# Gated delta layer plus two more blocks: the front's last steps reordered, and four transposes moved one block later

### What is the reference?

```python
q = silu(_dconv(x @ Wq, cqw, cqb)); k = silu(_dconv(x @ Wk, ...)) * DK ** -0.5; v = silu(_dconv(x @ Wv, ...))
a = sigmoid(x @ Wa + ba); beta = sigmoid(x @ Wb + bb)
def step(S, ins):
    qt, kt, vt, at, bt = ins
    err = einsum('bhvk,bhk->bhv', S, kt) - vt
    Sn = at[..., None] * S - bt[..., None, None] * err[..., None] * kt[:, :, None, :]
    return (Sn, einsum('bhvk,bhk->bhv', Sn, qt))
...
x = x + attn(layernorm(x)); x = x + cross_attn(layernorm(x), ctx); x = x + mixture(x)
```

### What was edited?

On POOL the decay steps and the gram masks are put between other units. The SiLU products of the last two units (22 and 23) are cut at token 32: the first 32 tokens of both, then `inverse(0)`, then the 480 others. On ACT the first chunk's `decay_ends` and its two `later_gram` come after the sigmoids in the program, not ahead of them. On DVE `build_dots(0)` moves from ahead of the last pair of units to a place between the first and the second tap of that pair. On PE the eight transposes of `turn_back` are four in a chunk's second block (`i == 1`) and four in its third (`i == 2`). The work is the same.

```diff
--- before.py
+++ after.py
@@ -669,20 +669,36 @@
                 pool.wait_ge(sigmoid_ready, u + 1)
                 nc.gpsimd.tensor_tensor(out=dst, in0=acc[:, u % 4], in1=sig[:, u % 2], op=ALU.mult).then_inc(silu_ready, 1)
 
-            for u in range(3 * H):
+            def first_values(u):
+                pool.wait_ge(sigmoid_ready, u + 1)
+                nc.gpsimd.tensor_tensor(out=VO[:, UNITS[u][0], 0:CH], in0=acc[:, u % 4, 0:CH], in1=sig[:, u % 2, 0:CH],
+                                        op=ALU.mult).then_inc(silu_ready, 1)
+
+            def later_values(u):
+                me.did(nc.gpsimd.tensor_tensor(out=VO[:, UNITS[u][0], CH:L], in0=acc[:, u % 4, CH:L], in1=sig[:, u % 2, CH:L],
+                                               op=ALU.mult))
+
+            for u in range(3 * H - 2):
                 times_sigmoid(u)
                 if u == 15:
                     pool.wait_ge(decay_ready, H)
                     pool.wait_ge(decay_ones_ready, 2 * HALF)
-                if 15 <= u < 15 + HALF + 2:
-                    work_out_decays(nc.gpsimd, me, 0, (u - 14,))
-                if u == 19:
+                    work_out_decays(nc.gpsimd, me, 0, (1, 2))
+                if u in (16, 17):
+                    work_out_decays(nc.gpsimd, me, 0, (u - 13,))
+                if u == 18:
                     pool.wait_ge(pickers_ready, C // 2)
                     own_gram(0)
+                if u == 19:
+                    work_out_decays(nc.gpsimd, me, 0, (HALF + 1,))
+                    own_gram(1)
                 if u == 20:
-                    own_gram(1)
-                if u == 22:
-                    inverse(0)
+                    work_out_decays(nc.gpsimd, me, 0, (HALF + 2,))
+            for u in (3 * H - 2, 3 * H - 1):
+                first_values(u)
+            inverse(0)
+            for u in (3 * H - 2, 3 * H - 1):
+                later_values(u)
 
             for m in range(NBLK):
                 o, i = m // NB, m % NB
@@ -876,14 +892,13 @@
                     beta_sigmoid()
                 if 4 <= u < 4 + 2 * H and u % 2 == 0:
                     interleave_keys(u // 2 - 2)
+                if u >= 2:
+                    unit_sigmoid(u - 2)
                 if u == 23:
                     decay_ends(0)
-                    act.wait_ge(pickers_ready, C // 2)
-                    later_gram(0, 0)
-                if u == 3 * H:
-                    later_gram(0, 1)
-                if u >= 2:
-                    unit_sigmoid(u - 2)
+            act.wait_ge(pickers_ready, C // 2)
+            later_gram(0, 0)
+            later_gram(0, 1)
 
             for m in range(NBLK - 1):
                 o, i = m // NB, m % NB
@@ -1229,13 +1244,12 @@
                                                stop=True)
                     ins.then_inc(state_read, 1)
 
-            def turn_back(o):
-
-                for w in range(2):
-                    wait(pe, state_read_kept, 2 * (o - 1) + w + 1)
-                    for j in range(HG):
-                        ins = nc.tensor.transpose(PS[:, STATE_BANK + w, j * P:(j + 1) * P], ST[:, HG * w + j], ident[:, :])
-                    ins.then_inc(state_turned_back, 1)
+            def turn_back(o, w):
+
+                wait(pe, state_read_kept, 2 * (o - 1) + w + 1)
+                for j in range(HG):
+                    ins = nc.tensor.transpose(PS[:, STATE_BANK + w, j * P:(j + 1) * P], ST[:, HG * w + j], ident[:, :])
+                ins.then_inc(state_turned_back, 1)
 
             def first_grams(u):
 
@@ -1283,9 +1297,11 @@
                     own_gram(m // 2 + 2)
                 if i == 1:
                     if 1 <= o < NCH - 1:
-                        turn_back(o)
+                        turn_back(o, 0)
                     if o + 1 < NCH:
                         later_gram(o + 1, 0, m // 2 + 3)
+                if i == 2 and 1 <= o < NCH - 1:
+                    turn_back(o, 1)
                 if i == 3 and o + 1 < NCH:
                     wait(pe, own_gram_kept, min(m // 2 + 2, NBLK // 2))
                     wait(pe, later_gram_kept, GN * (o + 2))
@@ -1703,8 +1719,26 @@
             taps = [Steps(dve, even_tap_done), Steps(dve, odd_tap_done)]
 
 
+            def build_dots(m):
+
+                u, b, i = m // NB % 2, m % 2, m % NB
+                dve.wait_ge(first_dots_ready, m + 1)
+                dve.wait_ge(decays_ready, m // NB + 1)
+                D = DEC[:, u, :, i].unsqueeze(1)
+                nc.vector.tensor_tensor(out=N[m % 3][:, :, :, 0:2 * QUAD],
+                                        in0=PS[:, DOT_FIRST[m % 2], :].rearrange("p (y n c) -> p y n c", y=2, n=NP),
+                                        in1=D[:, :, :, 0:2 * QUAD].to_broadcast([P, 2, NP, 2 * QUAD]), op=ALU.mult)
+                dve.wait_ge(second_dots_ready, m // 2 + 1)
+                nc.vector.tensor_tensor(out=N[m % 3][:, :, :, 2 * QUAD:3 * QUAD],
+                                        in0=PS[:, DOT_SECOND, b * 2 * NP * QUAD:(b + 1) * 2 * NP * QUAD].rearrange(
+                                            "p (y n c) -> p y n c", y=2, n=NP),
+                                        in1=D[:, :, :, 2 * QUAD:3 * QUAD].to_broadcast([P, 2, NP, QUAD]),
+                                        op=ALU.mult).then_inc(decayed_dots_ready, 1)
+
             def convolve(u0):
                 for j in range(1, 4):
+                    if u0 == 3 * H - 2 and j == 2:
+                        build_dots(0)
                     for u, st in ((u0, taps[0]), (u0 + 1, taps[1])):
                         h, q = UNITS[u]
                         if j == 1:
@@ -1719,22 +1753,6 @@
                             st.did(ins)
                         else:
                             ins.then_inc(conv_ready, 1)
-
...
             def by_errors(out, m, s0, y, t0, t1, err):
 
@@ -1828,10 +1846,10 @@
                 if u0 in COLUMNS_AFTER:
                     beta_columns(COLUMNS_AFTER[u0])
             dve.wait_ge(conv_ready, 3 * H - 2)
-            me.link(nc.vector.memset(X, 0.0))
-            build_dots(0)
+            me.did(nc.vector.memset(X, 0.0))
             convolve(3 * H - 2)
             build_dots(1)
+            me.settle()
             dve.wait_ge(silu_ready, 3 * H)
             for m in range(NBLK):
                 solve(m)
```

More of the change, by code:

```diff
@@ L1721, in convolve @@
                             ins.then_inc(conv_ready, 1)
[L1723 to L1737, removed]
             def by_errors(out, m, s0, y, t0, t1, err):
```

### What does the profiler show before the change?

The page is one execution under the profiler, slowest core; times in us unless marked ns, Lnnn a source line. Parts: engine busy times, 40 slices in busy tenths (PEclk is TensorE's granted clock), DMA queues, the critical chain, the costliest instruction groups (busy, mean ns, idle before and its releaser), DMA issues.

```text
span 693.9 us, 12106 instructions; the slowest of 8 cores (686.1 to 693.9 us)
## 1 busy us (share of the span) xinstructions
PE 587.7 (85%) x3782; PEld 410.7 (59%) x3782; DVE 488.7 (70%) x1382; ACT 323.1 (47%) x818; POOL 349.3 (50%) x907
## 2 busy tenths in 40 slices
PE   7999678888889888889988859787666898879997
PEld 5444457777778777878877753264443445563333
DVE  5788668899889989998998986446697045591112
ACT  2577514555455555545554614336523761542121
POOL 6245686788878878887887850060070520200000
PEclk9999859999999999999999989999889799999999
DMA  3225000000000000000000006052000000732600
GB/s 103 65 72 171 20 0 1 2 1 2 1 1 1 2 1 2 1 2 1 2 1 1 2 0 202 11 206 76 1 1 1 12 2 1 272 129 78 253 20 9
DMA packets 12640, 30.04 MB, mean 43 GB/s; under 512 B 2544, under 2 KB 9328, under 8 KB 10272
## 3 DMA queue, kind: packets, MB, share of 16 engines
q1 hardware_dynamic: 12576, 29.26, 12.5%
HBM read 29.13 MB, written 0.13 MB: 42 GB/s over the span
## 4 chain that ended last, share of the span: by engine, by line
PE 53%; DVE 20%; POOL 15%; ACT 6%; issue 5%; DMA 0%; POOLq 0%; SPq 0%; DVEq 0%; ACTq 0%
PE PS L1124 6%; PE PS L1166 6%; PE PS L1604 4%; PE PS L1217 4%; PE PS L1227 4%; PE PS L1188 3%; PE PS L1492 3%; DVE scratch L1991 3%; PE PS L1176 3%; POOL scratch L478 2%; DVE PS L1742 2%; PE PS L1317 2%; PE PS L1583 2%; PE PS L1199 2%; DVE scratch L1714 2%
## 5 line engine op out<-in xcount | busy, mean ns | idle before, releaser
L1166 PE MATMUL PS<-scratch 128*128 128x128 f32 x572 | 85.0, 306 | 13.6 <-POOL scratch L615 10.7
L1166 PEld LDWEIGHTS PS<-scratch 128*128 128x128 f32 x572 | 79.7, 218 | 19.9 <-POOL scratch L615 11.1
L1714 DVE SCALAR_TENSOR_TENSOR scratch<-PS,cw,scratch 128x511 f32<-128x511 f32 (+2 forms) x72 | 48.7, 740 | 13.3 <-ACT scratch L797 13.2
L1742 DVE TENSOR_TENSOR PS<-scratch,PS 128x96 f32<-128x96 f32 (+1 forms) x192 | 52.5, 273 | 6.6
L1124 PE MATMUL PS<-xT,scratch 128*128 128x512 f32 x128 | 56.5, 597 | 0.1
L1188 PE MATMUL PS<-scratch 128*128 128x72 f32 x252 | 41.6, 287 | 15.2 <-ACT scratch L837 15.2
L837 ACT ACTIVATE scratch<-PS 128x256 f32<-128x256 f32 x63 | 24.3, 386 | 52.5 <-PE PS L1199 52.5
L1188 PEld LDWEIGHTS PS<-scratch 128*128 128x128 f32 x252 | 33.8, 195 | 25.1 <-ACT scratch L837 23.1
L1729 DVE TENSOR_TENSOR scratch<-PS,scratch 128x512 f32<-128x512 f32 x64 | 43.5, 679 | 4.2 <-PE PS L1166 4.2
L1742 DVE TENSOR_TENSOR scratch<-scratch,PS 128x256 f32<-128x256 f32 (+1 forms) x128 | 44.1, 345 | 0.0
L829 ACT ACTIVATE scratch<-PS,scratch 128x128 f32<-128x128 f32 x112 | 32.3, 383 | 24.2 <-POOL scratch L646 24.2
(11 more groups left out here) (284 smaller groups left out, 1536.3 us busy)
## 6 DMA issues: line engine op xcount, KB each, us to landing
scratch<-w_gate_up SPq DMA_DIRECT2D x10, 1024.0 KB, 8.8
scratch<-w_qkva SPq DMA_DIRECT2D x32, 128.0 KB, 2.0
kept<-w_gate_up SPq DMA_DIRECT2D x4, 1024.0 KB, 6.5
scratch<-w_down SPq DMA_DIRECT2D x10, 128.0 KB, 8.3
kept<-w_o SPq DMA_DIRECT2D x1, 1024.0 KB, 9.1
kept<-slots SPq DMA_DIRECT2D x1, 1024.0 KB, 4.7
KQ<-w_gate_up SPq DMA_DIRECT2D x1, 1024.0 KB, 5.8
VO<-w_gate_up SPq DMA_DIRECT2D x1, 1024.0 KB, 4.9
```

The lines of the kernel that those rows point to most:

```text
L1166: ins = nc.tensor.matmul(PS[:, DOT_FIRST[m % 2], :].rearrange("p (a t s) -> p a t s", t=C, s=HALF)[:, :, :, s], pick[:, s, :], own_block[: ...
L1714: ins = nc.vector.scalar_tensor_tensor(out=acc[:, u % 4, j:L], in0=PS[:, u % 6, 0:L - j], scalar=cw[:, h, 5 * q + 3 - j:5 * q + 4 - j], in ...
L1742: return nc.vector.tensor_tensor(out=out, in0=from_half[:, :, t0 - s0:t1 - s0], in1=err.unsqueeze(2).to_broadcast([P, NP, t1 - t0, HALF]), ...
```

### What were the times without the change?

| | before |
|---|---|
| median of 3 runs | 696.23 us |
| the profiled execution | 695.74 us |
| its slowest core's span | 693.9 us (cores 686.1 to 693.9) |
| busy shares of that core | PE 85%, DVE 70%, POOL 50%, ACT 47% |
| mean granted PE clock, of the eight cores | 0.943 to 0.958 of full speed |
| `times_sigmoid`, a product of 128x512 on POOL (line 670) | 1274 ns each |
| a tap on DVE (line 1714) | 740 ns each |
| DVE's first `solve` begins | 89.56 us |
| a chunk, from one state update to the next | 134.79 to 154.83 us, 20.0 us |
| granted clock from 84 to 92 us, and from 92 to 96 us | 0.51, and 0.50 |
| granted clock from 116 to 124 us, and from 136 to 156 us | 1.00, and 1.00 |

### What was predicted before the run?

A chain through all engines was taken to limit the front's end, and POOL's mask the third block's matmuls in later chunks. 696.2 - 3.8 (front) - 0.7 (chunks) = 691.7 us, range 687.5 to 695.0 us.

### What happened to the run time?

The kernel now needs 1.2% less time.

| | before | changed |
|---|---|---|
| median | 696.75 us (10 runs) | 688.24 us (10 runs) |
| ratio | | 0.9876, 95% interval 0.9858 to 0.9894 |
| spans of the eight cores, profiled execution | 686.1 to 693.9 us | 680.3 to 687.2 us |
| their mean granted PE clock | 0.943 to 0.958 | 0.952 to 0.962 |

The kernel became 8.6 us faster (0.0124 of 696.2 us), inside the predicted range but nearly twice the predicted gain of 4.5 us. The medians are taken over all executions and the ratios over those alone in which no part of the chip ran slowed down, so a ratio can differ from the quotient of the two medians.

The account below looks back on a forecast made before the run.

Parts of the forecast that it names:

- The term of the split: Third block of later chunks: four transposes fill PE's 0.51 us wait; 0.05 us in each of 14 chunks, 0.7 us.
- The front's term: Front's end up to block 1: first solve 4.3 us earlier, 3.6 us kept together, 3.8 us taken.
- its first steps: Front's end: earlier mask and dots give 2.8 us, shorter product way and overlapped inverse about 1.5 us.
- POOL's slack in block 1: POOL's keys for block 1 ended at 93.82 us, DVE began it at 95.63 us: 1.8 us of slack.
- the 1.5 us that the prediction gave to the shorter way and the overlapped inverse: Before the first solve: one whole product of 1.27 us leaves its way and block 0's inverse overlaps other work.
- The other side: Third block: transposes don't fit the wait, matmuls 0.55 us later in 14 chunks, 7.7 us, giving 700.1 us; no separate chance.
- the chunks' term: Later chunks: the split of the transposes gains 0.05 us in each of 14 chunks, 0.7 us in all.
- The 2 us either way: Chunk 0: its half clock on 16 matmuls may end sooner or later, moving the sum by 2 us either way.

Follow-up runs that it names:

- the reordered front alone: The changed kernel with all eight transposes of turn_back in the second block again; 693.98 us against 695.77 us for the kernel before, ratio 0.9955 (0.9932 to 0.9979).

### Why was the prediction right in its range and wrong in its shares?

**The main cause.** The larger part of the gain comes from the split, that is, from the four transposes moved out of a chunk's second block into its third, and it comes from PE's clock. In the kernel before PE waited 0.5 us for POOL's mask ahead of the third block's 16 matmuls. In 31 of 112 steps from chunk to chunk (14 on each of eight cores) the granted clock fell to half as they began (0.53 of full speed over 3.6 us in the stretch read). They then took 3.1 to 3.7 us instead of 2.05 us, and the step took 21.4 us instead of 20.0 us. The changed kernel has one such step. With the split alone there are none, nor with the four transposes merely done twice so that the wait is filled and nothing is taken out. With the split undone in the changed kernel they come back, 29 and 39 of 112 in two executions.

From the first state read to the last (the start of ACT's first copy of the state's reads, in chunk 1 and in chunk 15) the median core took 285.2 us before, 280.2 us in the changed kernel, 280.2 and 280.1 us with the split alone, 280.2 us with the transposes done twice, and 284.6 and 287.4 us with the reordered front alone. In the totals the split alone took 691.65 us where the kernel before took 695.77 us, ratio 0.9910 (0.9875 to 0.9944), and the front alone 693.98 us, ratio 0.9955 (0.9932 to 0.9979). By the ratios these are 6.3 us (3.9 to 8.7) and 3.1 us (1.5 to 4.7).

The Trainium skill, in TensorE: Matmul & The Clock Gate, section "A second HAM failure mode: psum-queue depth-cycling", describes a bf16 kernel in which short and frequent idle times between groups of matmuls make the clock go back and forth between its two levels. The trace agrees for this float32 kernel, with idle times of 0.53 us and less ahead of the group that runs at half clock. The Trainium skill states on the same page, section "Part 4: PE-mode transpose", that transposes do not count as PE's activity in the way matmuls do. If they did not count at all, filling a wait with them would change nothing. Here four added float32 transposes in each chunk, 0.66 us of PE's time, took the long steps from 31 to 0 of 112, and the measurement decides.

**The term of the split was mis-sized.** The prediction counted 0.05 us in each of 14 chunks for the split, 0.7 us in all, since the transposes would fill the wait and POOL would still set when the matmuls run. As far as it went this was right: steps at full clock take 20.0 us before and after, and the transposes cost nothing where they now stand. What the term left out is that the steps of the kernel before are not all 20.0 us. It took one chunk of 20.0 us as the measure of all and put the half clock down to chunk 0 alone. The term is 5.3 us at the last state read, and 6.3 us by the ratio of the times. So the larger part of the gain comes through a mechanism that the prediction did not have. It was there to read: the granted clock from 156 to 400 us was 0.97 to 0.98 on the eight cores, not 1.00, and on the chain of waits that ended last the state updates lie 21.4 or 21.5 us apart four times (the first at 174.83 and 196.31 us), beside 20.0 us.

**The front's term was too large in the end, though its first steps held.** The prediction expected the first solve 4.3 us earlier; behind it, it added up 3.6 us that are kept, and took 3.8 us without saying why. Measured were 4.8 us at the first solve and at block 1, on the median core. Part of that may be the execution and not the change: in three more with the old front (the split alone twice, the transposes done twice once) the first solve began at 88.2 to 88.7 us and not at 89.6 us, and against those the gain is 3.4 to 3.9 us. The steps were as argued: DVE's wait for the dots shrank from 2.49 to 0.47 us, the dots themselves ran at full clock, and POOL's slack in block 1 was used up to a new wait of 0.37 us. But only 3.7 us were left at block 4 and 2.8 us at the first state read (112.2 us against 115.0 us; 112.1 to 112.4 us in three executions with the new front, 114.6 to 115.0 us in four with the old one). The step that failed is that what is kept at block 1 stays kept. On the way the clock falls once more. Chunk 0 has no transposes to put into its third block, and there POOL, which now does the later 480 tokens of two products ahead of block 1, lets PE wait on five of eight cores (changed kernel, PE's timeline, slowest core):

```profile
99.68 3.51 PE L1181 MATMUL PS<-scratch 128*128 128x128 f32 x16 [1.46 <-POOL scratch L615]
```

In the kernel before the same matmuls of chunk 0 had no wait and took 2.05 us on all eight cores:

```profile
102.72 2.05 PE L1166 MATMUL PS<-scratch 128*128 128x128 f32 x16
```

From block 2 to block 3 the medians of the eight cores now lie 6.24 us apart, where it was 4.88 us. The cut of the products at token 32, part of the 1.5 us that the prediction gave to the shorter way and the overlapped inverse, brought block 1 forward by 1.8 us and the first state read by nothing: with whole products again both kernels reach it at 112.2 us. In that kernel no core waits for the mask in chunk 0's third block, and on seven of eight cores the 16 matmuls take 2.05 us; in the changed kernel six of eight take 3.24 to 3.78 us. So the cut brings PE there ahead of POOL's mask, and the half clock takes the gain back. That the wait by itself is the cause is not shown: one of those six cores had no wait, and with the front alone one core waited 1.18 us and still took 2.05 us.

**The other side did not come.** The forecast's way to a slower time was that the transposes do not fit the wait and push each chunk back by 0.55 us. They need 0.66 us, and 0.2 to 0.3 us of a wait are still left behind them, because PE comes out of its shorter second block 0.3 us earlier (4.63 us instead of 4.92 us from its transposes to the third block).

**What stays open.** In the profiled executions the work behind the last state read took 291.6 us on the median core of the changed kernel and 289.6 us before, so about 2 us are given back in stages that the change doesn't touch. The split alone has 290.8 us there and the front alone 290.4 us. No run tells why; the spread over the cores of one execution is 4 to 6 us. Measured at the state reads, the front's term was too large by 1.0 us and the chunks' term too small by 4.6 us, and the forecast lay 3.5 us above the measured time. The 2 us either way in the prediction were meant for the clock of chunk 0, not for a fall of the clock in later chunks; that the measured time still lies inside the range, by 0.7 us, is luck.

### What carries over to other kernels?

Before you price a move inside a loop, measure every pass of the loop on every core, not one: here passes that were 1.4 us longer, three in ten, were worth 5.3 us, where the move had been priced at 0.7 us. A short wait of PE ahead of a dense group of matmuls can cost more than its own length (0.5 us of wait, 1.4 us of time), and work that has to be done anyway may be put into it for nothing. And a stage's gain has to be read where the stage ends: 4.8 us at the first solve were 2.8 us one chunk later.

### What did the runs show of the hardware?

- The granted clock is not a matter of the long idle times alone. In the pass shown it fell to half after 2.4 us in which PE was idle for half of the time, with no single wait over 0.53 us. It did so in 31 of 112 passes of the same code and not in the other 81, whose waits are as long. With the wait filled by four 128x128 transposes it fell in none; with 0.2 to 0.3 us of the wait left it fell in none of 224 (the split alone, twice) and in one of 112 (the changed kernel).
- The fall recurs: within one core the long steps are mostly three apart (20.0, 20.0, 21.4 us), once the first has come. Cores of one execution have their first one anywhere from the first step to the seventh. So two executions of one kernel can differ by it: the reordered front alone had 29 in one execution and 39 in another, and its last state read began at 397.5 and at 399.2 us.
